# Pooling weights through a DRAM scratch, norms an iteration earlier, first scores ahead of the second G

**Trace summary.** One profiled execution on the slowest core, in us unless ns is written; L12 is line 12 of the kernel. 1 busy time (PEld: TensorE's weight loads), 2 busy tenths in 40 slices (PEclk: granted clock), 3 DMA queues, 4 the chain that ended last, 5 costly groups with the idle time before them and its releaser, 6 DMA issues.

```text
span 273.1 us, 4642 instructions
## 1 busy us (share of the span) xinstructions
PE 186.2 (68%) x1828; PEld 128.7 (47%) x1828; DVE 132.1 (48%) x271; ACT 114.5 (42%) x191; POOL 78.3 (29%) x71
## 2 busy tenths in 40 slices
PE   8995589040000939730099969978788999999980
PEld 4341245030000727520068757756565777777750
DVE  3276574061410225461017566747121878877881
ACT  1032325030100425540026858887867266666500
POOL 7122220133041123324022246486120222222200
PEclk9997757757555777995559999999995999999997
DMA  6997128887878888787700010000000000000000
GB/s 174 355 379 139 31 10 27 35 30 37 33 34 54 27 39 27 44 29 39 51 4 2 0 31 2 2 2 4 1 2 0 2 15 15 14 17 14 15 14 14
DMA packets 18995, 12.06 MB, mean 44 GB/s; under 512 B 12699, under 2 KB 18971, under 8 KB 18974
## 3 DMA queue, kind: packets, MB, share of 16 engines
q1 hardware_dynamic: 17438, 11.44, 39.2%
q10 hardware_dynamic: 1536, 0.33, 0.6%
HBM read 7.15 MB, written 0.77 MB: 29 GB/s over the span
## 4 chain that ended last, share of the span: by engine, by line
PE 58%; issue 23%; DVE 6%; DMA 5%; ACT 4%; POOL 1%; SPq 1%; DVEq 0%; ACTq 0%; POOLq 0%
PE bank L905 13%; DMA wb<-wexp 5%; PE bank L795 5%; PE bank L783 5%; PE bank L806 4%; PE bank L758 4%; PE bank L891 4%; PE bank L770 4%; PE bank L711 4%; PE bank L817 3%; PE bank L740 3%; PE bank L703 2%; PE bank L906 2%; PE bank L733 2%; DVE hT L574 2%
## 5 line engine op out<-in xcount | busy, mean ns | idle before, releaser
L750 PE MATMUL bank<-ident,XQ 128*128 128x128 f32 x32 | 7.9, 338 | 49.2 <-issue 48.1
L445 ACT COPY C<-bank 128x752 f32<-128x752 f32 x16 | 12.6, 785 | 55.0 <-PE bank L795 55.0
L342 POOL TENSOR_TENSOR Ex<-Ex,rrec 128x752 f32<-128x752 f32 x16 | 23.9, 1494 | 40.7 <-DVE rrec L602 40.6
L590 DVE TENSOR_REDUCE rmax<-bank 128x16 f32<-128x752 f32 x16 | 15.0, 936 | 39.8 <-PE bank L770 39.8
L332 POOL TENSOR_TENSOR prod<-x_sb,wb 128x752 f32<-128x752 f32 x8 | 14.2, 1773 | 64.8 <-DMA wb<-wexp 64.8
L385 POOL TENSOR_TENSOR h_fine<-x_sb,h_coarse 128x752 fp32r<-128x752 f32 x8 | 14.4, 1797 | 51.8 <-ACT h_coarse L461 41.0
L750 PEld LDWEIGHTS bank<-ident,XQ 128*128 128x128 f32 x32 | 4.2, 166 | 52.7 <-issue 49.9
L574 DVE TENSOR_REDUCE hT<-prod 128x94 f32<-128x752 f32 x16 | 14.6, 920 | 27.8 <-POOL prod L332 27.8
L600 DVE TENSOR_REDUCE rsum<-Ex 128x16 f32<-128x752 f32 x16 | 15.0, 936 | 22.7 <-ACT Ex L433 22.7
L905 PE MATMUL bank<-wd_coarse,h_coarse 128*128 128x512 f32 x48 | 23.5, 489 | 0.0
L770 PE MATMUL bank<-GXall,XQ 64*64 64x188 f32 x256 | 16.4, 374 | 9.9 <-DVE Ex L592 9.9
(11 more groups left out here) (96 smaller groups left out, 356.5 us busy)
## 6 DMA issues: line engine op xcount, KB each, us to landing
x_sb<-in_x_dram SPq DMA_DIRECT2D x8, 750.0 KB, 10.9
wb<-wexp SPq DMA_DIRECT2D x32, 94.0 KB, 11.4
out_dram<-osb SPq DMA_DIRECT2D x48, 11.8 KB
XQ<-XQ SPq DMA_DIRECT2D x8, 94.0 KB, 4.1
wd_sb<-in_L_ffn_Wd_dram SPq DMA_DIRECT2D x2, 256.0 KB, 7.4
k_sb<-in_L_attn_K_dram ACTq DMA_DIRECT2D x2, 64.0 KB, 3.8
VOg<-in_L_attn_VO_dram ACTq DMA_DIRECT2D x4, 32.0 KB, 6.2
w_sb<-in_L_ffn_W_dram SPq DMA_DIRECT2D x2, 64.0 KB, 8.9
```

Source lines behind the costliest of these rows:

```text
L342: pool.tensor_tensor(v, v, rrec[k % 2][:, :].unsqueeze(2).to_broadcast([P, 16, NW]), ALU.mult).then_inc(s_pn, 1)
L590: link(dve, nc.vector.tensor_reduce(rmax[:, :].rearrange("p (h g) -> p h g", h=2), sS, AX.X, ALU.max), s_max, k + 1)
```

**Old kernel.**

| what | value |
|---|---|
| time, median of 3 | 275.78 us (271.96 to 278.93) |
| the profiled execution's own time | 274.94 us |
| its span | 273.1 us |
| mean granted TensorE clock | 0.831 |
| busy: PE / DVE / ACT / POOL | 186.2 / 132.1 / 114.5 / 78.3 us |
| the chain that ended last: PE / issue / DVE / DMA | 58% / 23% / 6% / 5% of the span |

**Task.**

```python
# pooling: x is (64, 64, 375), padded to 376 = 47 windows of 8
scores = einsum('bwkf,of->bwko', xp, w) + b
weights = softmax(scores, axis=2)          # over the 8 steps of a window
h = sum(xp * weights, axis=2)              # (64, 47, 64)

# attention on n = layernorm(h)
s = einsum('bhtr,bhur->bhtu', n @ Q, n @ K) / sqrt(64)
h = h + einsum('bhtd,hde->bte', softmax(s) @ n, VO)

# experts on n = layernorm(h)
H = gelu(n @ W1 + b1)                      # 256 hidden
p = softmax(H @ Wg + bg);  e = argmax(p)
h = h + p[e] * (H @ Wd[e] + bd[e])
```

**Modification.**

- The weights of group 2 (wexp's third slice, 32 rows) are stored to a DRAM scratch `wrows` by four DMAs; rounds 8 to 15 read them from there, with two DMAs each in the place of four.
- swap(1) is issued ahead of round 11, not behind it. Product and window sum of rounds 10 and 11 share an iteration, and rounds 12 to 15 run one iteration earlier.
- Norms 1, 2 and 3 start an iteration earlier. The copy of the centred values out of PSUM goes from ACT to DVE, ACT squares that copy, and the inverse root moves to the next iteration.
- In DVE's iteration, the scores' maximum and subtraction come ahead of the norm's scaling and of the window sums.
- The cut of the expert weights on DVE moves from iteration 12 to 0, its two copies on ACT from 13 to 1 and 2.
- The scores of step 0 come ahead of G of step 1. The idle matmuls of the start are placed anew, and some orders of the start change.

The diff, whole:

```diff
--- before.py
+++ after.py
@@ -73,6 +73,7 @@
         wsum = sb("wsum", [P, NW])
         wrec = sb("wrec", [P, NW])
         wbc = sb("wbc", [P, 2, T])
+        wrows = nc.dram_tensor("wrows", [4, 4, 2, T], F32, kind="Internal").ap()
         wb = [sb(f"wb{s}", [P, 2, T]) for s in range(NWB)]
         prod = sb("prod", [P, 2, 2, T])
         hT = sb("hT", [P, NPAIR, NW])
@@ -174,7 +175,7 @@
         s_mean, s_sq, s_cen, s_var, s_ln, s_rstd, s_xn, s_xn2 = [
             sem(n) for n in ("s_mean", "s_sq", "s_cen", "s_var", "s_ln", "s_rstd", "s_xn", "s_xn2")]
         s_wb = [sem(f"s_wb{s}") for s in range(NWB)]
-        s_qload = sem("s_qload")
+        s_qload, s_wrows = sem("s_qload"), sem("s_wrows")
         s_swap = [sem(f"s_swap{q}") for q in range(NQ)]
         s_g, s_gev, s_s, s_max, s_sub, s_exp, s_sum, s_rec, s_pn = [
             sem(n) for n in ("s_g", "s_gev", "s_s", "s_max", "s_sub", "s_exp", "s_sum", "s_rec", "s_pn")]
@@ -205,9 +206,10 @@
             return pair, g, i // 4, i % 4
 
 
-        ROUNDS = {1 + i: EARLY + i for i in range(NROUND - EARLY)}
-        LN_AT = {1: 1, 5: 2, 9: 3, 12: 4, 14: 5, 16: 6}
+        ROUNDS = {1: [8], 2: [9], 3: [10, 11], 4: [12], 5: [13], 6: [14], 7: [15]}
+        LN_AT = {0: 1, 4: 2, 8: 3, 12: 4, 14: 5, 16: 6}
         BIAS_AT = {11: 0, 12: 1, 13: 2, 14: 3, 15: 4}
+        COARSE_AT = {1: 0, 2: 1}
         LAST = NSTEP + 3
         GELU_AT = {NSTEP + 1: 0, NSTEP + 2: 1}
 
@@ -251,22 +253,29 @@
                     sp.dma_start(XQ[half * F:half * F + F, q, :, 1, 0:NW],
                                  XQ[(1 - half) * F:(2 - half) * F, q, :, 0, 0:NW]).then_inc(s_swap[q], 16)
 
+            def store_weights():
+
+                sp.wait_ge(s_wprob, 3)
+                for tile in range(4):
+                    sp.dma_start(wrows[:, tile, :, :].rearrange("s b t -> s b t"),
+                                 wexp[32 * tile:32 * tile + 8, 2, :]).then_inc(s_wrows, 16)
+
             def spread_by_dma(n):
                 i = n - EARLY
-                sp.wait_ge(s_wprob, 3)
+                _, _, s, tile = place(n, 0)
+                if i == 0:
+                    sp.wait_ge(s_wrows, 64)
                 after(sp, s_prodp, n - NWB + 1 if i >= NWB else 0)
-                for j in range(2):
-                    _, g, s, tile = place(n, j)
-                    for b2 in range(2):
-                        row = 32 * tile + 2 * s + b2
-                        sp.dma_start(wb[i % NWB][b2 * F:b2 * F + F, j, :],
-                                     wexp[row:row + 1, g, :].unsqueeze(1).to_broadcast([1, F, T])).then_inc(s_wb[i % NWB], 16)
+                for b2 in range(2):
+                    sp.dma_start(wb[i % NWB][b2 * F:b2 * F + F, :, :],
+                                 wrows[s, tile:tile + 2, b2, :].unsqueeze(0).to_broadcast([F, 2, T])).then_inc(s_wb[i % NWB], 16)
 
             swap(0)
-            for n in range(8, 12):
+            store_weights()
+            for n in range(8, 11):
                 spread_by_dma(n)
             swap(1)
-            for n in range(12, 16):
+            for n in range(11, 16):
                 spread_by_dma(n)
             swap(2)
             swap(3)
@@ -328,7 +337,7 @@
                 after(pool, s_pool, n - 1)
                 if n >= EARLY:
                     i = n - EARLY
-                    pool.wait_ge(s_wb[i % NWB], 64 * (i // NWB + 1))
+                    pool.wait_ge(s_wb[i % NWB], 32 * (i // NWB + 1))
                     pool.tensor_tensor(prod[:, n % 2, :, :], x_sb[:, 2 * n:2 * n + 2, :], wb[i % NWB][:, :, :], ALU.mult).then_inc(s_prodp, 1)
                     return
                 pool.wait_ge(s_wcp, n + 1)
@@ -372,8 +381,8 @@
             for i in range(LAST + 1):
                 if live(i - 1):
                     normalise(i - 1)
-                if i + 1 in ROUNDS:
-                    product(ROUNDS[i + 1])
+                for n in ROUNDS.get(i + 1, []):
+                    product(n)
                 if i in BIAS_AT:
                     split_bias(BIAS_AT[i])
                 if i == 13:
@@ -410,11 +419,8 @@
                 nc.scalar.copy(wbc[:, n % 2, :], psW(n, 1)).then_inc(s_wcp, 1)
 
             def spread(n):
-                act.wait_ge(s_mean, n + 1)
-                nc.scalar.activation(sq[:, :], psLN(n), ACT.Square).then_inc(s_sq, 1)
-                after(act, s_xn, min(n, NQ))
-                after(act, s_xn2, n - NQ)
-                nc.scalar.copy(cen[:, :], psLN(n)).then_inc(s_cen, 1)
+                act.wait_ge(s_cen, n + 1)
+                nc.scalar.activation(sq[:, :], cen[:, :], ACT.Square).then_inc(s_sq, 1)
 
             def inverse_root(n):
                 act.wait_ge(s_var, n + 1)
@@ -473,10 +479,10 @@
             copy_weights(2)
             copy_weights(3)
             spread(0)
+            inverse_root(0)
+            window_exp(2)
             copy_weights(4)
-            inverse_root(0)
             copy_weights(5)
-            window_exp(2)
             copy_weights(6)
             copy_weights(7)
             evac_g(0)
@@ -485,6 +491,8 @@
                     evac_t(i - 3)
                 if live(i - 1):
                     exp(i - 1)
+                if i - 1 in LN_AT:
+                    inverse_root(LN_AT[i - 1])
                 if i == NSTEP + 1:
                     act.wait_ge(s_fload, FLOADS)
                     act.preload_act_table_set("gelu_and_others")
@@ -496,12 +504,10 @@
                     evac_g(i + 1)
                 if i in GELU_AT:
                     gelu(GELU_AT[i])
-                if i in LN_AT:
-                    inverse_root(LN_AT[i])
-                if i == 13:
+                if i in COARSE_AT:
+                    c = COARSE_AT[i]
                     act.wait_ge(s_wbits, 1)
-                    for c in range(HCH):
-                        nc.scalar.copy(wd_coarse_by_e[:, c], wd_cut[:, c]).then_inc(s_wcoarse, 1)
+                    nc.scalar.copy(wd_coarse_by_e[:, c], wd_cut[:, c]).then_inc(s_wcoarse, 1)
 
             coarse_hidden(0)
             act.preload_act_table_set("natural_log_exp_and_others")
@@ -574,8 +580,15 @@
                 nc.vector.tensor_reduce(hT[:, 2 * n:2 * n + 2, :], prod[:, n % 2].rearrange("p j (w k) -> p j w k", k=WIN),
                                         AX.X, ALU.add).then_inc(s_pool, 1)
 
+            def centred(n):
+                dve.wait_ge(s_mean, n + 1)
+                after(dve, s_xn, min(n, NQ))
+                after(dve, s_xn2, n - NQ)
+                nc.vector.tensor_copy(cen[:, :], psLN(n)).then_inc(s_cen, 1)
+
             def scale(n):
                 dve.wait_ge(s_rstd, n + 1)
+                dve.wait_ge(s_cen, n + 1)
                 q = n % NQ
                 c = cen[:, :].rearrange("p (r t) -> p r t", t=NW)
                 v = rstd[:, :].rearrange("p (r t) -> p r t", t=NW)
@@ -618,29 +631,36 @@
             window_sum(2)
             window_sum(3)
             window_probs(1)
+            centred(0)
+            window_max(2)
             scale(0)
             direct(4)
-            window_max(2)
             direct(5)
+            window_probs(2)
             window_sum(4)
             direct(6)
             window_sum(5)
             direct(7)
-            window_probs(2)
             window_sum(6)
             window_sum(7)
             for i in range(LAST + 1):
                 if live(i - 1):
                     row_sum(i - 1)
+                if i == 0:
+                    max_sub(0)
+                    centred(LN_AT[0])
+                else:
+                    if i in LN_AT:
+                        centred(LN_AT[i])
+                    if live(i):
+                        max_sub(i)
+                if live(i - 4):
+                    residual(i - 4)
                 if i - 1 in LN_AT:
                     scale(LN_AT[i - 1])
-                if i in ROUNDS:
-                    window_sum(ROUNDS[i])
-                if live(i):
-                    max_sub(i)
-                if live(i - 4):
-                    residual(i - 4)
-                if i == 12:
+                for n in ROUNDS.get(i, []):
+                    window_sum(n)
+                if i == 0:
                     dve.wait_ge(s_fload, FLOADS)
                     nc.vector.tensor_scalar(wd_bits[:, :], wd_sb[:, :, :, :].rearrange("p c e f -> p (c e f)").bitcast(I32),
                                             COARSE, None, ALU.bitwise_and).then_inc(s_wbits, 1)
@@ -683,6 +703,7 @@
                                         ALU.add).then_inc(s_fin, 1)
 
             choose(0)
+            centred(7)
             scale(7)
             mix(0)
             for t in range(1, NT):
@@ -705,10 +726,10 @@
                 if s == slots - 1:
                     last.then_inc(s_score, 1)
 
-            def idle_work(n):
+            def idle_work(n, where=0):
 
                 for _ in range(n):
-                    mm(bank[:, 0, 0:T], warm[:, 0:P], warm[:, :], start=True, stop=True)
```

(24 more changed lines are left out.)

**Outcome.** The edit saved 24.3% of the run time.

The kernel after takes 208.35 us (median of three runs, 206.29 to 209.79); before it was 275.78 us. The ratio is 0.757, interval 0.729 to 0.785. A second measurement of the same kernel, beside more runs of before, gave 0.7575, interval 0.751 to 0.764. The ratios compare the fast runs of both kernels, so they differ somewhat from the ratios of the medians.

A forecast was written before the change was run, and what follows sets the result against it. The prediction held the kernel bound by the broadcast of the pooling weights through one in-order queue. Its sum, -59.7 us of waits + 4 given back - 2 for the new order = -57.7, took 275.8 to 218 us, range 209 to 232.

The forecast's parts named there:

- The main cause: Before the eight late products: GpSimd waits 64.8 us for the broadcast of pooling weights, read from single rows of wexp.
- three waits: In the chain: 13.7 us of broadcast, then 27.0 and 19.0 us of issue, 59.7 us in all, go from the path.
- the store and the restart: 4 us given back: the store's round trip before the first product, and the restart of the pipeline.
- The three terms: Broadcast 13.7 us, less the 4 us given back, and issue of 27.0 and 19.0 us, all taken off the path.
- a round from DRAM at 1.7 us: Rounds 8 to 15: each reads 376 KB from the DRAM scratch at 218 GB/s.
- The wait in the second place: In the one in-order queue: a quarter's swap stands behind four rounds, so TensorE stops; with fast reads it lands in time.
- the term for the new order: Norms an iteration ahead, their copy on DVE, coarse cut in early iterations, earlier first scores: perhaps 2 us more gained.
- the main term: The broadcast and issue waits taken off the path, 59.7 us, with 4 us given back.
- The strongest case for the other side: DRAM is as slow for 64 readers of one 1,504-byte row; waits stay, store adds 3 us: 279 us; no separate chance.

**Why the prediction missed its range.**

**The main cause was right.** The prediction held that the kernel was bound by the broadcast of the pooling weights, DMAs that each read one SBUF row 64 times. The runs show it: within a round such a DMA of 94 KB took 3.54 us, 27.2 GB/s. With the DRAM scratch alone and every order as before, the kernel took 216.0 us beside 277.8, ratio 0.789 (0.779 to 0.798); with the new orders alone it took 273.75, ratio 0.994 (0.986 to 1.002). With the slow reads kept in number, bytes and order, but taken from 64 partitions in the place of one (the weights are then the wrong ones), each landed in 2.1 us in the place of 11.4 and the kernel took 209.7 us, one run.

**Its size was nearly right, in part by luck.** The prediction took three waits away (13.7, 27.0 and 19.0 us) and gave 4 us back for the store and the restart, 55.7 us in all. The scratch alone gave 0.211 x 275.78 = 58.3 us, 55.7 to 60.9 by its interval. In the traces the way from the first matmul of G for step 0 to that for step 8 fell by 57.9 us, in these parts (the stalls begin at 61.74 and 118.25 us in the kernel before, at 58.15 and 81.42 us with the scratch alone):

| part | before, us | scratch alone, us | shorter by | forecast |
|---|---|---|---|---|
| step 0 to the first stall | 26.13 | 18.44 | 7.69 | 13.7 - 4 = 9.7 |
| first stall to step 4 | 27.63 | 3.05 | 24.58 | 27.0 |
| step 4 to the second stall | 28.88 | 20.22 | 8.66 | nothing |
| second stall to step 8 | 19.54 | 2.60 | 16.94 | 19.0 |

The three terms came 6.5 us short together. The first read still landed only 8.2 us after SyncE had begun to issue the store, and the swaps, which the prediction had land in time, came late: TensorE idles 2.46 and 2.26 us there. What it put at nothing, the stretch between the two stalls, made up for it with 8.7 us: 6.3 us less idle time and 2.3 us less busy time of the same matmuls at a higher granted clock (0.89 against 0.83). It also put a round from DRAM at 1.7 us, where one read of 188 KB, half a round, took 3.6 us to land. That cost little, as GpSimd waited for the first round alone (9.5 us).

**The wait in the second place was read rightly.** The prediction said that the swap of a normed quarter stood behind four rounds in one in-order queue, so that TensorE stopped too. With the swaps issued by ScalarE on its own queue, steps 4 and 8 came 15.1 and 17.0 us sooner after step 0. That alone was worth 10.3 us (ratio 0.963, 0.951 to 0.975), since the rounds themselves were late as well.

**The step that failed is the term for the new order.** The prediction put the norms an iteration ahead, their copy on DVE, the coarse cut of the expert weights in early iterations and the earlier first scores at "perhaps 2 us more", with no row of a trace behind it. All that the change has beside the scratch measured 8.6 us, 5.5 to 11.8, from the ratios 0.789 without and 0.7575 with it. That is 6.6 of the 9.7 us between the forecast 218 us and the measured 208.35; 2.6 more are the main term. The low end of 209 was missed by 0.65 us. With the slow reads the same orders are worth nothing measurable. Once the reads are fast, the way of each new quarter is the next bound: DVE scales it, a DMA of 2.4 us swaps it, TensorE flips it. With the scratch alone TensorE idles 2.46 and 2.26 us there, at quarters 1 and 2; in the kernel after the first is still 2.63, the second 0.78.

**Most of that gain is seen as clock, which the sum did not hold.** From step 0 to step 8 the scratch alone has 44.3 us, TensorE busy for 35.65 (15.11 + 20.54 by its stretches); the kernel after has 38.2 and 30.51, for the same 419 matmuls. Of 6.1 us only 1.0 is idle time, and 5.1 is TensorE at a granted clock of 0.90 and 1.00 (up to step 4, and from there) in the place of 0.66 and 0.90. Each of the two profiles is of the longest run of its measurement; a shorter run of the kernel after has 30.44 us busy there, and the kernel with the scratch and DVE's new order alone (maximum and subtraction ahead of the scaling, the old start of TensorE) 34.95. What the prediction counted were waits alone. But the clock is not the orders' alone: the kernel with the rows of 64 partitions has every order as before, its first round arrives 4.2 us sooner than with the scratch alone, and its 419 matmuls took 32.80 us. How much of the 5.1 us the orders bring, beyond what an earlier first round would bring, stays open.

**Which part of the order does it is half shown.** DVE's new order alone, on top of the scratch, made the kernel 7 us slower (ratio 0.814 against 0.789): it sets the scaling behind the maximum, and TensorE then idled 5.36 us ahead of quarter 2 and 4.07 us ahead of quarter 3, against 2.26 and 2.07. It pays only together with the rest. The norms an iteration earlier, their copy on DVE, the coarse cut, the new start of TensorE, the earlier rounds 11 to 15 and the earlier swap of quarter 1 are together worth 8.6 + 7 = some 16 us beside that order; they were not run apart. The new start has a mark of its own in the traces: the eight G matmuls of step 0 took 0.91 us in all three traces of kernels that have it and 1.6 us in all five of kernels that don't. How much of the 8.6 us it brings stays open.

**The strongest case for the other side didn't come.** It held that DRAM would be as slow as SBUF for 64 readers of one row. Reads of 188 KB from the scratch landed in 3.6 us.

**What to carry to other kernels.**

A DMA that spread one SBUF row over 64 partitions was bound here by the one row that it read (27.2 GB/s). Sending the row through DRAM cured it. Reads of as many bytes spread over 64 source partitions were fast too, so copies of the row on several partitions might do as well; that was not run. Ask of each in-order queue not only when its data comes but what small transfer stands behind it. When the bound goes, size the rest of a change on the schedule without that bound, and count what the granted clock gives back where idle time falls. Don't judge one move of an order alone when it is paid for by another.

**What the runs showed of the hardware beyond that.**

- The same 419 matmuls took 38.57 us at a mean granted clock of 0.67 (kernel before, steps 0 to 8) and 30.51 us at 0.96 (kernel after).
- With the scratch and DVE's new order, a DVE instruction of 0.49 us with both inputs in SBUF (the scaling, 128x376) took 1.83 us when it began 0.36 us after a GpSimd product of 1.78 us, and ended 0.41 us after it. The Trainium skill, SBUF — State Buffer, section "Who interferes with whom", says that a DVE instruction with two SBUF inputs contends with a GpSimd instruction that reads SBUF; the trace agrees, as the 1.83 us are 1.42 us up to the product's end and 0.41 us more.
- Issued by ScalarE on its own queue, the swaps of quarters 1 and 2 passed the slow reads that SyncE's queue still held. But the six DMAs of swaps 1 to 3 landed in 6.9 us (median), where the swaps of the kernel after landed in 2.4 (median). The Trainium skill, DMA: Bandwidth & Descriptors, section "Issuing engines are not separate DMA queues", has all of them interleave on the same 16 DMA engines; the trace agrees, as the swaps became slower beside the reads.
